# Residual input scaled in place by GpSimd and added by accumulating float32 transposes

**Profiler page.** One profiled execution on the slowest core, in us unless ns is written; L12 is line 12 of the kernel. 1 busy time (PEld: TensorE's weight loads), 2 busy tenths in 40 slices (PEclk: granted clock), 3 DMA queues, 4 the chain that ended last, 5 costly groups with the idle time before them and its releaser, 6 DMA issues.

```text
span 2476.2 us, 54245 instructions
## 1 busy us (share of the span) xinstructions
PE 2362.7 (95%) x20794; PEld 1524.8 (62%) x20794; DVE 2089.6 (84%) x3368; ACT 1825.8 (74%) x2834; POOL 641.1 (26%) x451
## 2 busy tenths in 40 slices
PE   4799998999899999999999999999999999999899
PEld 0455555555466666666666666666666666666688
DVE  7769888888778888888888888888888888888876
ACT  5477778888777777877777787777777777777732
POOL 1132232332233222333332223233212222221100
PEclk9899999999999999999999999999999999999999
DMA  9999999999998989999999999999988888889971
GB/s 360 311 217 223 192 183 194 180 193 224 201 196 181 197 182 213 181 199 223 201 213 182 210 186 196 184 191 228 202 174 170 180 172 163 171 166 173 182 188 52
DMA packets 1234737, 484.99 MB, mean 196 GB/s; under 512 B 1139632, under 2 KB 1197872, under 8 KB 1232048
## 3 DMA queue, kind: packets, MB, share of 16 engines
q1 hardware_dynamic: 1234480, 481.53, 92.4%
HBM read 137.20 MB, written 56.66 MB: 78 GB/s over the span
## 4 chain that ended last, share of the span: by engine, by line
PE 64%; DVE 20%; issue 5%; ACT 4%; SPq 2%; DMA 1%; POOL 0%; ACTq 0%; POOLq 0%
PE proj L1016 33%; PE scores L958 10%; DVE neg L1558 9%; PE values L977 9%; PE proj L1050 8%; DVE p_pair L1567 7%; ACT p_pair L1209 3%; DVE bias L1561 2%; PE proj L1056 1%; PE misc L1068 1%; SPq L762 1%; ACT late L1201 1%; DMA w_sb<-w_dram 1%; PE values L992 1%; PE values L984 1%
## 5 line engine op out<-in xcount | busy, mean ns | idle before, releaser
L1016 PE MATMUL proj<-w_sb,xn_sb 128*128 128x384 f16 x6144 | 1035.2, 327 | 20.8 <-DMA w_sb<-w_dram 13.2
L1201 ACT ACTIVATE late<-scores,bias,l_scale 128x1024 f32<-128x1024 f32 x512 | 615.6, 1203 | 344.9 <-DVE bias L1561 325.8
L1016 PEld LDWEIGHTS proj<-w_sb,xn_sb 128*128 128x128 f16 x6144 | 587.2, 98 | 425.4 <-issue 25.9
L1567 DVE TENSOR_TENSOR p_pair<-late,p_pair 128x1024 f16<-128x1024 f32 x512 | 616.2, 1245 | 124.9 <-ACT p_pair L1209 124.8
L1558 DVE TENSOR_REDUCE neg<-scores 128x1 f32<-128x1024 f32 x512 | 623.0, 1217 | 107.0 <-PE scores L958 103.6
L1209 ACT ACTIVATE p_pair<-late 128x1024 f16<-128x1024 f32 x512 | 510.9, 1050 | 0.0
L977 PE MATMUL values<-pT,v_pair 128*64 128x256 f16 x6144 | 389.7, 277 | 14.6 <-ACT inv_row L1269 14.6
L958 PE MATMUL scores<-late 64*128 64x512 f16 x3072 | 376.1, 378 | 15.0 <-ACT late L1201 12.9
L977 PEld LDWEIGHTS values<-pT,v_pair 128*64 128x64 f16 x6144 | 319.0, 111 | 94.1 <-issue 70.3
L1474 POOL TENSOR_TENSOR rs<-ms,power 128x16 f32<-128x16 f32 x63 | 183.1, 2906 | 404.1 <-DVE ms L1581 403.7
L1050 PE MATMUL proj<-late,wo 128*128 128x256 f16 x2304 | 267.7, 273 | 1.3 <-issue 1.3
(11 more groups left out here) (183 smaller groups left out, 2023.6 us busy)
## 6 DMA issues: line engine op xcount, KB each, us to landing
w_sb<-w_dram SPq DMA_DIRECT2D x121, 384.0 KB, 4.1
o_dram<-oT_pair SPq DMA_DIRECT2D x124, 128.0 KB, 2.4
out<-late SPq DMA_DIRECT2D x54, 256.0 KB, 2.9
x_in<-in_x SPq DMA_DIRECT2D x25, 512.0 KB, 4.6
late<-in_x SPq DMA_DIRECT2D x25, 512.0 KB, 4.1
wq_raw<-in_L_cond_W_qkv SPq DMA_DIRECT2D x8, 1536.0 KB, 11.2
late<-o_dram SPq DMA_DIRECT2D x12, 1024.0 KB, 6.1
xn_dram<-late SPq DMA_DIRECT2D x21, 512.0 KB, 3.6
```

Of the source, the lines that this page charges most:

```text
L1016: last = nc.tensor.matmul(proj[:, t % 2, 0:6 * DH], xn_sb[:, t, i * K + c, :], w_sb[:, c, j, :], start=(c == 0 and i == j == 0), stop=(c = ...
L1201: nc.scalar.activation(prob[:, h, :], scores[:, h, :], ACT.Exp, bias=bias[:, s:s + 1], scale=const["l_scale"][:, 0:1], accum_out=total[:, ...
L1567: nc.vector.tensor_tensor(p_pair[:, s % 4, 1, :], prob[:, h, :], p_pair[:, s % 4, 0, :], ALU.subtract).then_inc(lo_done, 1)
```

**Timings so far.**

- profiled execution: time beside span: 2477.79 us median; span 2476.2 us
- busy share of the span: TensorE 95%, VectorE 84%, ScalarE 74%, GpSimd 26%
- granted TensorE clock, mean: 0.990
- 1000 to 1080 us (steady units): busy PE, DVE, ACT, POOL: 79.94, 69.31, 64.19, 25.86 us
- 2355 to 2476 us (the tail): busy PE, DVE, ACT, POOL: 113.49, 87.09, 33.35, 2.94 us
- 2405.3 to 2418.7 us (in the tail): busy PE, DVE: 13.40, 12.72 us
- TensorE's weight-load side idle before the scores, ended by the exponential, 715 to 2290 us: 7.2 us, 22 times
- fp32 residual products: 512 matrix instructions for 256 products
- scaling of the identity (ScalarE): 13 times, 0.403 us each
- GpSimd 128x1024 subtraction: 24 times, 2.757 us each
- GpSimd idle before step 3's low halves and before the next power: 4.92 and 11.51 us

**Computes.**

```python
xn = rms_norm(x, g_norm) * (1.0 + scale) + shift          # scale, shift from cond
q, k, v = split(xn @ W_qkv); q, k = rms_norm(q, g_q), rms_norm(k, g_k)
o = softmax(q @ k.T / 8) @ v
x = x + (o + o @ W_out)
y = causal_depthwise_conv(x, w=cond, taps=4)
out = x + y + b
```

**Change tried.** The block `xr` is multiplied in place on GpSimd by `back` (`x_residual`, one 128x1024 fp32 instruction per output part, 32 in all). TensorE adds it to the open sums with the plain identity as the moving operand and `is_transpose=True`, in place of a product with the scaled identity. The scaled identity, its scaling on ScalarE and the copies of the two scales on VectorE go; `read_y` takes its scale from the constant table and no longer waits for the copy. TensorE waits for `xr_up` (the multiply) instead of the load and the scaled identity.

```diff
 # TensorE: the residual of the output products
             def add_x(hh, xr_):
-                pe.wait_ge(last_xr_ld[1], 16)
-                pe.wait_ge(eye_done, U - K + 2)
+                pe.wait_ge(xr_up, U - K + 1)
                 for i in range(2):
                     for a in range(2):
                         nc.tensor.matmul(proj[:, hh, i * QG + a * P:i * QG + (a + 1) * P],
-                                         xr_[:, a, (2 * hh + i) * P:(2 * hh + i + 1) * P], eye_x[:],
-                                         start=False, stop=False)
+                                         xr_[:, a, (2 * hh + i) * P:(2 * hh + i + 1) * P], const["eye32"][:],
+                                         start=False, stop=False, is_transpose=True)
...
                     last = nc.tensor.matmul(dst[:, a * P:(a + 1) * P], xr_[:, a, (2 * hh + i) * P:(2 * hh + i + 1) * P],
-                                            eye_x[:], start=False, stop=(a == 1))
+                                            const["eye32"][:], start=False, stop=(a == 1), is_transpose=True)
...
-                free = ((last_oT_ld[g], 16), (o_low, NG * (U - 1) + g + 1), (last_xr_ld[i + 1], 16),
-                        (eye_done, U - K + 2), (y_ev, 2 * T + hh - 1))
+                free = ((last_oT_ld[g], 16), (o_low, NG * (U - 1) + g + 1), (xr_up, T + 1), (y_ev, 2 * T + hh - 1))
...
-                        free0 = ((oT_ld, 8 * (T - par) + 16), (xr_ld, 16 * (T + 1)), (eye_done, T - par + 2),
+                        free0 = ((oT_ld, 8 * (T - par) + 16), (xr_up, T + 1),
                                  (qkv_ev, K * w + 7) if qkv else (y_ev, 2 * T - 1))
...
-                                    ((oT_ld, 8 * (T - par) + 16), (last_xr_ld[0], 16), (eye_done, T - par + 2),
+                                    ((oT_ld, 8 * (T - par) + 16), (xr_up, T + 1),
 # ScalarE
-            def scaled_eye(T):
-                act.wait_ge(y_set, T + 2)
-                need(act, op_mm, 2 * T)
-                nc.scalar.activation(eye_x[:], const["eye32"][:], ACT.Copy,
-                                     scale=y_now[:, 1:2]).then_inc(eye_done, 2)
-
-            def read_y(T, scales, hh):
-                act.wait_ge(y_set, scales)
+            def read_y(T, hh):
                 act.wait_ge(op_mm, 2 * T + hh + 1)
...
-                                     scale=y_now[:, 0:1]).then_inc(y_ev, 1)
+                                     scale=const["y_scale"][:, T:T + 1]).then_inc(y_ev, 1)
...
-                        if outs and par == 0:
-                            scaled_eye(T)
...
-                    if last and p == 5:
-                        scaled_eye(U - K)
 # GpSimd
+            def x_residual(T):
+                i = T - (U - K - 1)
+                pool.wait_ge(*((xr_ld, 16 * (T + 1)) if i < 0 else (last_xr_ld[i], 16)))
+                block_ = xr[:] if i < 0 else last_xr[i]
+                nc.gpsimd.tensor_scalar(block_, block_, const["back"][:, T:T + 1], 1.0, ALU.mult,
+                                        ALU.mult).then_inc(xr_up, 1)
+
             def unit(u, par, qkv, xs, outs, fins):
-                w, v = u + 1, u + K
+                w, v, T = u + 1, u + K, u - K
                 begun = not (static(u) and u == 0)
+                last = u + 1 == U
                 for p in range(K):
+                    if last and p in (0, 2, 4):
+                        x_residual(T + p // 2)
...
                     if p == 3 and begun:
                         o_lower(u - 1, 3)
+                    if p == 3 and outs and not last:
+                        x_residual(T)
...
             in_units(unit, pool)
-            for g in range(2, 4):
-                o_lower(U - 1, g)
+            o_lower(U - 1, 2)
+            for T in range(U - K + 2, U - K + 4):
+                x_residual(T)
+            o_lower(U - 1, 3)
+            for T in range(U - K + 4, U):
+                x_residual(T)
 # VectorE
-            def set_scale(T):
-                need(dve, y_ev, 2 * T)
-                need(dve, eye_done, T)
-                for i, name in enumerate(("y_scale", "back")):
-                    nc.vector.tensor_scalar(y_now[:, i:i + 1], one[:], const[name][:, bass.ds(T, 1)], None,
-                                            ALU.mult).then_inc(y_set, 1)
...
-                        if outs and par == 0:
-                            set_scale(T)
...
-                    if last and p == 5:
-                        set_scale(U - K)
```

More of the change, by code:

```diff
@@ L504, in main @@
         oT_pair = sb("oT_pair", [P, 2, QG], F16)
-        eye_x = sb("eye_x", [P, P], F32)
-        one = sb("one", [P, 1], F32)
-        y_now = sb("y_now", [P, 2], F32)
         ends = sb("ends", [P, K, H], F32)
@@ L604, in main @@
         y_first = sem("y_first")
-        one_done = sem("one_done")
-        y_set = sem("y_set")
-        eye_done = sem("eye_done")
+        xr_up = sem("xr_up")
+        ends_set = sem("ends_set")
         op_mm = sem("op_mm")
@@ L1315, in read_last_y @@
                 nc.scalar.activation(yT_of(T)[:, 2 + i, H:H + QG], (proj[:, 1, 0:QG], last_y)[i], ACT.Copy,
-                                     scale=y_now[:, 0:1]).then_inc((y_first, y_ev)[i], 1)
+                                     scale=const["y_scale"][:, T:T + 1]).then_inc((y_first, y_ev)[i], 1)
             def read_out(T, hh):
@@ L1327, in unit @@
                     if last and p == 2:
-                        read_y(T, T - par + 2, 0)
+                        read_y(T, 0)
                     if last and p == 4:
-                        read_y(T, T - par + 2, 1)
+                        read_y(T, 1)
                     if p % 2 == 1 and p >= 3:
@@ L1338, in unit @@
                         if fins:
-                            read_y(T - 1, T + par, 1)
+                            read_y(T - 1, 1)
                         if xs:
@@ L1442, in _ @@
             in_units(unit, act)
-            scales = U - K + 2
             read_inverses(U - 1, 2)
-            read_y(U - K, scales, 0)
-            read_y(U - K, scales, 1)
+            read_y(U - K, 0)
+            read_y(U - K, 1)
             o_high(U - 1, 2)
-            read_y(U - K + 1, scales, 0)
+            read_y(U - K + 1, 0)
             inverse_rows(U - 1, 3)
             read_out(U - K - 1, 0)
-            read_y(U - K + 1, scales, 1)
+            read_y(U - K + 1, 1)
             read_out(U - K - 1, 1)
@@ L1456, in _ @@
             for T in range(U - K + 2, U):
-                read_y(T, scales, 0)
+                read_y(T, 0)
                 read_out(T - 2, 1)
                 if T + 1 < U:
-                    read_y(T, scales, 1)
+                    read_y(T, 1)
                 else:
@@ L1775, in unit @@
                         normalise(w, 1)
-            nc.vector.memset(ends[:], 0.0)
-            nc.vector.memset(one[:], 1.0).then_inc(one_done, 1)
-            dve.wait_ge(one_done, 1)
+            nc.vector.memset(ends[:], 0.0).then_inc(ends_set, 1)
+            dve.wait_ge(ends_set, 1)
             for v in range(K):
```

**Forecast.** It counted TensorE's savings only where TensorE sets the pace, with VectorE and ScalarE pacing from step 6's maximum to the next scores: 2477.8 - 2 - 6.7 + 1 - 0.3 = 2469.8 us, range 2461.5 to 2476.

**After the run.** Run time stayed within half a per cent, down by 0.24%.

The changed kernel took 2473.8 us (median of 17 runs, 2468.03 to 2478.73), against 2479.99 us for the kernel before beside it (17 runs, 2476.68 to 2483.67). The ratio is 0.9976, 95% interval 0.9968 to 0.9983: 6.0 us faster (4.2 to 7.9), 0.24%. The profiled execution of the changed kernel is one of its longer ones, 2477.16 us with a span of 2475.3 us, so the two traces differ by only 0.9 us in their spans.

The account below looks back on a forecast made before the run.

Parts of the forecast that it names:

- Faster by over 0.3%: Whole kernel: the outcome more than 0.3% faster than before, given a chance of 0.54.
- the case that had 0.42: Whole kernel: the outcome within 0.3% of the time before, given a chance of 0.42.
- A residual pair costs 0.45 us as products and 0.22 us as transposes: TensorE, one output part: four matrix instructions in 0.45 us become two, about 0.22 us; 128 pairs, about 29 us of work.
- Only step 5's pairs gain, about 0.1 us per unit: Steady units: pairs of steps 6 and 7 gain nothing, step 5's two give 0.1 us per unit over 23 units, 2 us.
- The multiplies might slow VectorE in every unit: Strongest opposite case: 32 GpSimd multiplies cost VectorE 0.7 us per unit over 23 units, giving 2486 us; slower had 0.04.
- The tail gives 6.7 us less 1 us of new waits on the convolution: Tail, TensorE back to back: 30 x 0.225 = 6.7 us gained, less 1 us as VectorE is nearly full where it begins.
- 0.3 us for the scale copies: Dropping the copies of the scales was to save some 0.3 us.
- The pairs ahead of that stretch: About two early pairs, counted with the tail's 28 full pairs at 0.225 us each.
- GpSimd's multiply is hidden, and in the last unit it ends before its product: GpSimd: the multiply falls in step 3, where it idles 5 to 11 us; in the last unit it ends before its product.
- The multiply takes about 3 us: GpSimd: one multiply's length, judged by its 1,024-element subtraction.

**Why the prediction was right in direction and range, and where a step missed.**

The forecast was 2469.8 us, 8 us faster than the 2477.8 us it started from. Measured were 2473.8 us beside 2479.99 us, 6.0 us faster (4.2 to 7.9). Faster by over 0.3% had the greater chance in the forecast, 0.54; what came is 0.24%, the case that had 0.42. **The main cause of the small gain**: TensorE gives up 29 us of work, but from step 5 of a unit to the next unit's scores VectorE and ScalarE set the time, so 22 steady units gained 2.9 us of 20. The second cause is the new multiply, which lengthens waits of TensorE in the last unit and the tail: with the multiply left out the kernel took 2469.0 us, about 5 us less. From the last unit's first scores to the end the profiled run gained 0.25 us (163.97 to 163.72 us); with the residual block of the last unit loaded four steps earlier the gain there was 4.5 us (159.50 us). The measured 6.0 us lie between the sums with either, 3.1 and 7.4 us.

- *A residual pair costs 0.45 us as products and 0.22 us as transposes*: right, 0.45 and 0.22 us in the two chains.
- *Only step 5's pairs gain, about 0.1 us per unit, because VectorE reaches the scores of step 6 hardly earlier*: right as a mechanism, and the size nearly so, 0.15 us per unit. With the transposes left only in steps 6 and 7 the unit period was 71.55 us, against 71.54 before and 71.39 with all; with one VectorE instruction ahead of step 6 cut short in both kernels the changed one was 0.45 us per unit ahead.
- *The multiplies might slow VectorE in every unit*: the units became no slower. Without the multiply the period was 71.38 us, against 71.39 us. VectorE's two low halves beside it took 2.83 us for 2.36, but VectorE then had 1.43 us to wait for the scores.
- *The tail gives 6.7 us less 1 us of new waits on the convolution, plus 0.3 us for the scale copies, so 6.0 us*: **this term was oversized, and it is the step that failed**. The measured 6.0 us less the 2.9 us of the steady units leave about 3 us for the end (an estimate), and the profiled run gained 0.25 us there. Without the multiply the tail's main stretch took 94.84 us instead of 99.84, 5.0 us of the 6.3 us that its 28 pairs are worth; the waits on the convolution there were 1.1 us, as forecast. The pairs ahead of that stretch, put at two, showed no gain: with the early load the last unit's stretch was 64.13 us, exactly that of the kernel before. No run singles out the 0.3 us of the scale copies. What the forecast put at nothing is the multiply, in the next two points.
- *GpSimd's multiply is hidden, and in the last unit it ends before its product*: wrong. The residual block of the last unit's step 0 is loaded late and lands at 2312.7 us; TensorE waited 3.32 us for load and multiply, and the 24 products behind the wait took 5.28 us for 2.78, at a mean granted clock of 0.66. The last unit became 2.7 us longer. Without the multiply the wait was 1.95 us and the products took 4.45 us, which made it only 0.3 us longer. With that load issued four steps earlier the wait, the low clock behind it and the 2.7 us were gone, and the kernel took 2470.68 us.
- *Not in the forecast*: two multiplies in the tail fall on VectorE's convolution, when it has no time in hand. Three steps took 2.27 us for 1.53, a copy of three values 1.01 us for 0.16, which is the 1.6 us by which TensorE's wait grew (1.81 us, against 0.22 us at this place without the multiply). As a later wait of 0.86 us went, the tail became 0.5 us longer by it; in the profiled run the clock fell behind the wait as well, 1.5 us more. The Trainium skill's page "SBUF — State Buffer", section "Who interferes with whom", says that a VectorE instruction with two SBUF inputs contends with a GpSimd instruction that reads SBUF, that one in a two-port mode contends with GpSimd too, and that the ports they share are an exclusive lock. The trace agrees: the copy ended at 2388.7 us with the multiply. The risk was to be placed where both engines work and VectorE is late, which is the tail and not the steady units.
- *The multiply takes about 3 us*: 1.12 us undisturbed, 2.08 us in the steady units. It was judged too high, from a subtraction with two inputs (2.757 us).

Open: how often the clock falls in the runs that were only timed. Of the six traces whose wait in the last unit's step 0 was 1.27 us or more, it fell behind it in four (waits of 1.95, 2.69, 2.86 and 3.32 us) and not in two (1.27 and 2.19 us). In the last unit it also fell behind waits of 2.1 to 2.2 us for the exponential, in every trace but that of the kernel before, with the multiply and without it, so what decides it is not shown. The changed kernel's runs differ by up to 10.7 us; up to the marker of unit 9, where the residual has hardly been touched, the eight traces already differ by 11.1 us (733.2 to 744.3), which is more than the change is worth.

**What to carry to other kernels.**

Less work on an engine that is 95% busy counts only in the steps in which that engine arrives last: put each removed piece into its step and look at what the next shared point waits for; here 0.15 us of a 0.9 us saving shortened the unit, and most of the rest became a wait. Work moved to an idle engine must be checked at the edges of the program, where its input arrives late and its consumer is early, and against every engine it can hold up; in the middle of this program it was hidden, at the end it took back about 5 us. A wait on TensorE can cost more than its length, as the clock may fall behind it.

**What the runs showed of the hardware that was not expected.**

- 128x128 fp32 transposes may be added into an open accumulation in PSUM beside fp16 products, at 0.11 us each in a row, without a pause at the change of mode: two take 0.22 us between fp16 products of 0.109 us each.
- Behind waits of 1.95 to 3.32 us TensorE's 24 fp16 products took 4.44 to 5.28 us instead of 2.78; behind one of 2.19 us they took 2.78 us. In the tail the clock fell behind a wait of 1.81 us and not behind waits of 1.70, 1.78 and 1.82 us. Equal waits did not have equal prices.
- A GpSimd instruction of 1.3 us held up a VectorE copy of three values for 0.85 us.
